# A chain of four graph layers on eight cores: the hand-written orders of steps on all engines are replaced by others

## The chip, the cores and the metric

One Trainium2 chip, all 8 cores. Every core works through two of the 16 graphs and none talks to another. The time is the device time of the slowest core in microseconds (us).

## The reference

Sixteen graphs of N = 512 nodes with D = 256 features, x (16, 512, 256) in float32, and an integer adjacency adj (16, 512, 512) go through four layers:

```python
...
# L0: encoder. bias = where(adj > 0, 0.1 * adj * adjf, -inf)
q, k, v = heads(_ln(x) @ wq + bq), ...          # 8 heads of 32
attn = softmax(q @ k.T / sqrt(32) + bias)
x1 = x + (attn @ v) @ wo + bo
x = x1 + gelu(_ln(x1) @ w1 + b1) @ w2 + b2      # 256 -> 1024 -> 256
# L1: 8 masked heads without an MLP
x = _ln(x + softmax(mask(q @ k.T * scale)) @ v @ Wo + bo)
# L2: one masked head of 256
x = layer_norm(x + softmax(mask(x @ Wq @ (x @ Wk).T / 16)) @ (x @ Wv) @ Wo + bo)
# L3: mean over the neighbours with each of 4 labels, then a GRU step
agg = einsum('dbmn,bnh->bmdh', weight_of_label, x)
out = relu(agg @ Wd.T + bd)
r, z = sigmoid(out @ Wri.T + x @ Wrh.T + b), sigmoid(out @ Wzi.T + x @ Wzh.T + b)
n = tanh(out @ Wni.T + bni + r * (x @ Wnh.T + bnh))
return _ln((1 - z) * n + z * x)
...
```

(condensed from the reference's four functions)

## The kernel before

**Stages.** A core's two graphs are 0 and 1. In the step names `kind.i@g` of the first phase, the encoder phase, g = 0 and 1 are layer L0 of the two graphs, and g = 2 and 3 are layer L1 of the same two; the steps of L2 and the first maps of L3 of graph 0 carry `@2` as well. In the second phase, the graph phase, g is the graph again, and it holds L2 of graph 1 and L3 of both.

**Orders.** `ORDERS` (from line 81 on) writes out, for each phase and each of the five instruction streams (pe is TensorE, act ScalarE, dve VectorE, pool GpSimd, sp SyncE, which issues all transfers), the list of its steps. `steps_of` (line 73) reads a list, and `encoder_phase` and `graph_phase` run through it once per engine and issue each step's instructions with semaphore waits for what the step reads and for the buffers that it overwrites. An engine takes its steps strictly in the order of its list, so a step whose input is late holds up all behind it. Nothing else sets the order: no planner runs when the kernel is built.

**Products.** Dense products are made of float32 parts: each operand is split into a high and a low part, and `product` (lines 298 to 303) adds three matmuls. So beside a step that makes a high part (ScalarE's `whi`, `fhia`, `qhi`, GpSimd's `hi`) stands one on VectorE that makes the low part by a subtraction (`wlo`, `floa`, `qlo`, `lo` L1137, `flo` L1620, `maplo`). Their results share two PSUM banks (`RING = 2`): a dense step may start only when the one two before it was read.

**Attention of eight heads.** For a graph 32 tiles of 128 queries are worked off, tile i with `score.i` (TensorE, one 128x512 matmul, L711), `row.i` (VectorE, adds the bias or mask and takes the row's extreme, L1071), `exp.i` (ScalarE, L887), `turn.i` (TensorE, four transposes, L718), `copy.i` (VectorE L1079 or ScalarE L893, in turns) and per four tiles `mix` (TensorE, L731). `score.i` multiplies a stacked operand: four heads' q and k parts, moved by `stack0.h@g` and `stack1.h@g` (SP, L600, for heads 0 to 3 and 4 to 7) into partitions of their own, each step four transfers of 128 KB. They wait for `qhi` and `qlo` of both q and k (for `stack0`, `qlo.1@g`), and for g > 0 also for the last score that read the place. `score.3@g` is the first reader of head 3, `score.18@g` of `stack1.2@g`.

**Around it.** `stats1`, `rstd1` (GpSimd) and `norm1` (L1051) normalise, `turna` (L691) transposes to features, `linea`/`lineb` scale and shift, `qk` and `v` are the projections; `spread` and `project` the output projection, `x1` the residual; `turnb`, `up.0` to `up.7`, `gelu`, `hi`, `lo`, `down.0` to `down.3`, `sum` the MLP. GpSimd's `res` (L633) and `addb2` (L637) add bias rows to the residual (128x1024), `mlpw.0` to `3` (L656/658) split w1 and w2 in halves, `nextsplit` (L662/664) and `thirdsplit` (L669/671) split the later layers' weights. SP's `firstw.0` to `5` load wq, wk, wv, wo, w1, w2 of L0, `nextw` those of L1, `thirdw` and `wdw` those of L2 and L3. `warm.n` (L704; in the graph phase L1382) are `WARM[n]` transposes of the identity, two instructions each, that compute nothing that is read: `WARM = (18, 14, 3, 5, 8, 5, 8)`.

**Graph phase.** `label.0` to `15` (TensorE, L1470 to 1474) sum neighbours per label from `map` products, `count` and `mean` (VectorE, L1644 to 1654) divide and add up; `score`, `row`, `exp`, `turn`, `mix`, `x1`, `stats`, `norm`, `turnout`, `flo` finish L2 of graph 1; `gate.0` to `7` the GRU's products, `sigmoid`, `tanh` (ScalarE), `reset` (L1665), `candin` (L1670), `change` (L1675), `new` (L1679) the GRU on VectorE; `turnn` (TensorE, L1508) transposes the result, and `stats3`, `centre`, `rstd3` (GpSimd), `norm3` (L1698) normalise it before `store`. GpSimd's `latesplit.0` to `5` (L1363/1365) split the six gate weights, its `res.0@1` (L1350) adds a bias row, its `keep` (L1373) multiplies the old state by z. `gatebias` (VectorE, L1624) adds two bias columns, twice.

```python
    for step in orders[engine].split():
        kind, _, place = step.partition(".")
...
                        for n, part in enumerate((src[:, 0::2], src[:, 0::3], src[:, 1:3], src[:, 1::2])):
                            sp.dma_start(stack[b][HD * n:HD * (n + 1), :, i].bitcast(F32), part)\
                                .then_inc(stacked[b][i], 16)
```

## Time and profile before

| | |
|---|---|
| median of 3 runs | 414.59 us (414.18 to 414.65) |
| the profiled execution: own time | 413.71 us |
| its span (slowest core, 0) | 411.9 us |
| spans of cores 0 to 7 | 411.9, 405.3, 409.6, 405.6, 406.3, 410.7, 411.1, 405.3 |
| busy, core 0: TensorE | 383.2 us (93%) |
| VectorE, ScalarE, GpSimd | 302.4 (73%), 250.5 (61%), 90.8 (22%) |
| mean granted TensorE clock, cores 0 to 7 | 0.979, 0.987, 0.982, 0.987, 0.985, 0.979, 0.979, 0.985 |

A span runs from the first to the last instruction of a core; the own time is that of the whole profiled execution, 1.8 us more. Timelines give the start and the duration of an instruction or of a run of like ones, and in brackets how long the engine stood idle before it and what released it. The clock is the share of full speed that the chip granted to TensorE.

### The profile page before, as it was taken

To read this page: it belongs to the slowest core of one execution; us is meant where nothing else is said; L and a number is where in the kernel's file an instruction comes from. 1 tells how busy PE (TensorE), PEld (TensorE's weight loads), DVE (VectorE), ACT (ScalarE), POOL (GpSimd) and SP (SyncE) were. 2 spreads that over 40 slices of the span, in tenths; PEclk is the share of its full clock that TensorE was granted. 3 is DMA by queue.
4 is the path that set the end of the run, shared out by engine and by line. 5 is a ranking of instruction groups with operands and counts; after the bars stand their busy time and mean duration, and the time that the engine had idled before them with its cause. 6 is when DMAs were issued, how large, how long until landed. Compare 5 with 4: busy or idle time off the path is not lost. (4 is left out here: it accounts for less than half of the span.)

```text
span 411.9 us, 9038 instructions; the slowest of 8 cores (405.3 to 411.9 us)
## 1 busy us (share of the span) xinstructions
PE 383.2 (93%) x3274; PEld 331.6 (80%) x3274; DVE 302.4 (73%) x688; ACT 250.5 (61%) x512; POOL 90.8 (22%) x93
## 2 busy tenths in 40 slices
PE   7999997999999999999999999996989999999961
PEld 6888886778998878789889888984978988888851
DVE  3899987896477697775779978877476885355595
ACT  2489997878977678976888878752323241312120
POOL 1100191056710012552600110011085100021031
PEclk9999999999999999999999999999899999999995
DMA  6897957800000685020365500000780000000011
GB/s 177 242 203 184 230 132 155 221 1 2 2 2 2 154 206 128 2 77 28 77 143 128 119 2 0 3 2 2 186 275 0 2 0 2 2 0 2 0 52 51
DMA packets 21899, 32.85 MB, mean 80 GB/s; under 512 B 2784, under 2 KB 10464, under 8 KB 21856
## 3 DMA queue, kind: packets, MB, share of 16 engines
q1 hardware_dynamic: 21856, 32.28, 31.2%
q8 instruction: 27, 0.44, 0.4%
q14 instruction: 16, 0.13, 0.1%
HBM read 14.44 MB, written 1.05 MB: 38 GB/s over the span
## 5 line engine op out<-in xcount | busy, mean ns | idle before, releaser
L887 ACT ACTIVATE encoder_prob<-encoder_prob,encoder_low 128x512 f32<-128x512 f32 x128 | 91.4, 718 | 5.3 <-DVE encoder_low L1071 4.7
L718 PE MATMUL encoder_turn_bank<-shared_ident,encoder_prob 128*128 128x128 f32 x512 | 74.3, 276 | 1.2 <-ACT encoder_prob L887 0.6
L718 PEld LDWEIGHTS encoder_turn_bank<-shared_ident,encoder_prob 128*128 128x128 f32 x512 | 60.4, 141 | 12.6 <-issue 3.6
L893 ACT ACTIVATE encoder_probT<-encoder_turn_bank 128x512 f32<-128x512 f32 x80 | 47.0, 592 | 21.5 <-PE encoder_turn_bank L718 20.4
L711 PE MATMUL encoder_score_bank<-encoder_stack 128*128 128x512 f32 x128 | 52.6, 450 | 3.0 <-DMA encoder_stack<-shared_parts 2.2
L1071 DVE CUSTOM_DVE_ANT_0 encoder_prob<-encoder_score_bank,shared_bias_arrived 128x512 f32<-128x512 f32 x64 | 42.3, 684 | 9.2 <-PE encoder_turn_bank L718 4.8
L1071 DVE CUSTOM_DVE_ANT_0 encoder_prob<-encoder_score_bank,shared_no_edge 128x512 f32<-128x512 f32 x64 | 42.6, 683 | 6.7 <-PE encoder_turn_bank L718 3.6
L1079 DVE COPY encoder_probT<-encoder_turn_bank 128x512 f32<-128x512 f32 x48 | 32.9, 685 | 4.8 <-PE encoder_turn_bank L718 4.7
L731 PE MATMUL encoder_mix_bank<-encoder_probT,encoder_value 128*32 128x128 f32 x1024 | 33.8, 275 | 0.0
L731 PEld LDWEIGHTS encoder_mix_bank<-encoder_probT,encoder_value 128*32 128x32 f32 x1024 | 26.3, 109 | 5.6 <-issue 5.2
L711 PEld LDWEIGHTS encoder_score_bank<-encoder_stack 128*128 128x128 f32 x128 | 22.6, 190 | 8.1 <-DMA encoder_stack<-shared_parts 2.7
L887 ACT ACTIVATION_READ_ACCUMULATOR encoder_prob<-encoder_prob,encoder_low 128x1 f32 x128 | 24.6, 192 | 0.0
L608 POOL TENSOR_SCALAR encoder_veps<-encoder_mean_var 128x4 f32<-128x4 f32 x6 | 1.5, 253 | 97.6 <-DVE encoder_mean_var L1045 97.6
L1137 DVE TENSOR_TENSOR encoder_hidden<-shared_gelu,encoder_hidden 128x512 fp32r<-128x512 f32 x16 | 16.1, 1029 | 5.9 <-POOL encoder_hidden L685 5.9
L301 PE MATMUL encoder_dense<-shared_w2h,encoder_hidden 128*128 128x256 f32 x64 | 18.5, 289 | 1.0 <-issue 1.0
L303 PE MATMUL encoder_dense<-shared_w2l,encoder_hidden 128*128 128x256 f32 x64 | 18.0, 282 | 0.0
L302 PE MATMUL encoder_dense<-shared_w2h,encoder_hidden 128*128 128x256 f32 x64 | 18.0, 281 | 0.0
L1373 POOL TENSOR_TENSOR shared_xres<-shared_xres,graph_prob 128x512 f32<-128x512 f32 x4 | 6.5, 1634 | 49.2 <-ACT graph_prob L1559 49.2
L1471 PE MATMUL graph_bank<-shared_feats,graph_probT 128*128 128x258 f32 x64 | 15.5, 286 | 2.0 <-DVE shared_bias_arrived L1654 2.0
L685 POOL CAST encoder_hidden<-shared_gelu 128x512 fp32r<-128x512 f32 x16 | 10.2, 651 | 30.9 <-ACT shared_gelu L958 20.9
L1550 ACT ACTIVATE graph_mapped_hi<-graph_bank 128x512 fp32r<-128x512 f32 x8 | 4.7, 599 | 20.2 <-PE graph_bank L303 20.2
L704 PE MATMUL encoder_mix_bank<-shared_ident 128*128 128x128 f32 x112 | 15.5, 299 | 1.6 <-POOL shared_ident L619 1.6
(373 smaller groups left out, 1058.0 us busy)
## 6 DMA issues: line engine op xcount, KB each, us to landing
encoder_stack<-shared_parts SPq DMA_DIRECT2D x64, 128.0 KB, 2.4
encoder_stack<-shared_adj SPq DMA_DIRECT2D x48, 128.0 KB, 3.2
encoder_stack<-encoder_hidden SPq DMA_DIRECT2D x16, 128.0 KB, 3.3
shared_xres<-x SPq DMA_DIRECT2D x4, 256.0 KB, 4.1
shared_gelu<-adj SPq DMA_DIRECT2D x1, 1024.0 KB, 11.3
shared_adj_arrived<-adj SPq DMA_DIRECT2D x1, 1024.0 KB, 15.7
shared_w1l_arrived<-L_gnn_w SPq DMA_DIRECT2D x1, 1024.0 KB, 8.3
shared_w2l_arrived<-L_gnn_w SPq DMA_DIRECT2D x1, 1024.0 KB, 11.9
```

The costliest lines, as they stand in the source:

```text
L301: pe.matmul(out, lh, rh, start=first, stop=False)
L302: pe.matmul(out, ll, rh, start=False, stop=False)
L303: return pe.matmul(out, lh, rl, start=False, stop=last)
L704: pe.matmul(mix_bank[:, 0, 0:P], ident[:], ident[:], start=True, stop=True)
L711: pe.matmul(score_bank[:, n % SCORES], stack[b][:, 0, h, q * P:(q + 1) * P], stack[b][:, 1, h], start=True, stop=True).then_inc(scores, 1)
L718: mm = pe.transpose(turn_bank[:, n % 2, b * P:(b + 1) * P], prob[:, n % PROBS, b * P:(b + 1) * P], ident[:])
L731: mm = pe.matmul(mix_bank[HD * h:HD * (h + 1), 0, q * P:(q + 1) * P], value[s][:, t, HD * (GH * b + h):HD * (GH * b + h + 1)], probT[:, qu ...
L887: act.activation(prob[:, n % PROBS], prob[:, n % PROBS], ACT.Exp, bias=low[s][:, column(i):column(i) + 1], scale=-1.0, accum_out=total[s][ ...
L893: act.activation(probT[:, n // GH % 2, n % GH], turn_bank[:, n % 2], ACT.Copy)\
L1071: dve.tensor_tensor_reduce(prob[:, n % PROBS], score_bank[:, n % SCORES], (bias if g < GRAPHS else no_edge)[s][:, q], -HEAD_SCALE, 3e38, A ...
L1079: dve.tensor_copy(probT[:, n // GH % 2, n % GH], turn_bank[:, n % 2]).then_inc(copied_dve, 1)
L1137: dve.tensor_tensor(hidden[:, 1, i % 4], gelu[:, i % 4], hidden[:, 0, i % 4].bitcast(F32), ALU.subtract).then_inc(hid_lo.of(g), 1)
```

## The change

Only the lists in `ORDERS` change. Every engine runs the same steps as before, each once, with the same instructions, tiles, waits and sizes; functions, buffers and `WARM` stay. All lists are rewritten more or less; the diff below shows the places of which the prediction speaks, in the order encoder phase (pe, dve, pool, sp), graph phase (pe, dve, pool, sp). What is left out moves single rows, exponentials, copies, scores and turns of the attention past each other by a few places, and the ScalarE lists in the same way (`whi.3@0` from behind `val.0@0` to behind `copy.6@0`; `whi.1@0` ahead of `linea.0@0`; in the tail `tanh.0@1` ahead of `sigmoid.2@1`).

```diff
...
-            warm.0@0 turna.0@0 turna.1@0 warm.1@0 qk.0@0 qk.1@0 warm.2@0 v.0@0 v.1@0 qk.2@0 qk.3@0 turna.0@1 warm.3@0
-            score.0@0 score.1@0 turna.1@1 warm.4@0 score.2@0 turn.0@0 turn.1@0 v.0@1 score.3@0 score.4@0 score.5@0
...
-            mix.5@0 score.0@1 score.1@1 turn.28@0 turn.29@0 mix.6@0 score.2@1 score.3@1 turn.30@0 turn.31@0 spread.0@0
...
-            turn.30@3 turn.31@3 mix.6@3 mix.7@3 spread.1@3 turnout.0@2 turnout.1@2 warm.6@2 project.0@3 project.1@3
-            map.0@2 map.1@2 map.2@2 map.3@2
+            warm.0@0 warm.1@0 warm.2@0 turna.0@0 turna.1@0 warm.3@0 qk.0@0 qk.1@0 v.0@0 v.1@0 qk.2@0 qk.3@0 turna.0@1
+            turna.1@1 score.0@0 score.1@0 warm.4@0 score.2@0 turn.0@0 turn.1@0 score.3@0 score.4@0 score.5@0 v.0@1
...
+            mix.5@0 turn.28@0 score.0@1 mix.6@0 turn.29@0 score.1@1 score.2@1 turn.30@0 turn.31@0 spread.0@0 score.3@1
+            turn.0@1 score.4@1 mix.7@0 turn.1@1 spread.1@0 score.5@1 turn.2@1 score.6@1 score.7@1 turn.3@1 score.8@1
...
+            mix.6@3 mix.7@3 spread.1@3 turnout.0@2 turnout.1@2 project.0@3 project.1@3 map.0@2 map.1@2 map.2@2 map.3@2
+            warm.6@2
...
-            stats1.0@0 stats1.1@0 stats1.0@1 norm1.0@0 linea.1@0 wlo.0@0 floa.0@0 floa.1@0 wlo.1@0 stats1.1@1 wlo.2@0
-            mask.0@1 qlo.0@0 qlo.1@0 norm1.0@1 noedge.0@0 mask.0@0 qlo.2@0 noedge.0@1 edge.0@0 qlo.3@0 row.0@0 row.1@0
...
-            copy.9@0 row.13@0 row.14@0 row.15@0 row.16@0 copy.12@0 wlo.3@0 row.17@0 row.18@0 copy.14@0 row.19@0
-            qlo.0@1 row.20@0 copy.17@0 row.21@0 qlo.1@1 row.22@0 copy.19@0 row.23@0 row.24@0 row.25@0 row.26@0 qlo.2@1
...
-            row.13@2 lo.2@1 row.14@2 lo.3@1 row.15@2 copy.12@2 sum.0@1 row.16@2 sum.1@1 row.17@2 row.18@2 copy.14@2
...
+            stats1.0@0 stats1.1@0 norm1.0@0 wlo.0@0 linea.1@0 floa.0@0 wlo.1@0 floa.1@0 wlo.2@0 stats1.0@1 stats1.1@1
+            qlo.0@0 qlo.1@0 mask.0@1 norm1.0@1 noedge.0@0 mask.0@0 qlo.2@0 qlo.3@0 noedge.0@1 edge.0@0 row.0@0 row.1@0
...
+            copy.9@0 row.13@0 row.14@0 qlo.0@1 row.15@0 copy.12@0 row.16@0 wlo.3@0 row.17@0 row.18@0 copy.14@0
+            row.19@0 qlo.1@1 row.20@0 row.21@0 copy.17@0 row.22@0 copy.19@0 row.23@0 row.24@0 qlo.2@1 row.25@0
...
+            row.12@2 lo.2@1 lo.3@1 copy.9@2 row.13@2 sum.0@1 row.14@2 copy.12@2 row.15@2 row.16@2 sum.1@1 row.17@2
...
-            ident.0@0 rstd1.0@0 rstd1.0@1 mlpw.0@0 mlpw.1@0 res.0@0 mlpw.2@0 rstd2.0@0 addb2.0@0 res.0@1 hi.0@0
-            nextsplit.0@2 hi.1@0 hi.2@0 nextsplit.1@2 hi.3@0 mlpw.3@0 nextsplit.2@2 hi.4@0 hi.5@0 hi.6@0 hi.7@0
-            rstd2.0@1 hi.0@1 hi.1@1 hi.2@1 hi.3@1 res.0@2 addb2.0@1 hi.4@1 hi.5@1 nextsplit.3@2 hi.6@1 hi.7@1
-            thirdsplit.0@2 res.0@3 thirdsplit.1@2 thirdsplit.2@2 thirdsplit.3@2 rstd2.0@2 res2.0@2 rstd3.0@2 ones.0@2
-            rstd2.0@3
+            ident.0@0 rstd1.0@0 rstd1.0@1 mlpw.0@0 res.0@0 mlpw.1@0 rstd2.0@0 mlpw.2@0 res.0@1 mlpw.3@0 hi.0@0 hi.1@0
+            hi.2@0 hi.3@0 nextsplit.0@2 nextsplit.1@2 addb2.0@0 hi.4@0 hi.5@0 nextsplit.2@2 hi.6@0 hi.7@0 rstd2.0@1
+            hi.0@1 hi.1@1 hi.2@1 addb2.0@1 hi.3@1 hi.4@1 hi.5@1 hi.6@1 hi.7@1 thirdsplit.0@2 res.0@2 thirdsplit.1@2
+            thirdsplit.2@2 nextsplit.3@2 res.0@3 thirdsplit.3@2 rstd2.0@2 res2.0@2 rstd3.0@2 ones.0@2 rstd2.0@3
...
-            loadadj.0@0 firstw.3@0 stack0.0@0 stack0.1@0 stack0.2@0 stack0.3@0 stack1.0@0 stack1.1@0 rows.0@0
-            stack1.2@0 stack1.3@0 firstw.4@0 firstw.5@0 stack0.0@1 stack0.1@1 stack0.2@1 stack0.3@1 stack1.0@1
-            nextw.2@2 stack1.1@1 nextw.0@2 nextw.1@2 stack1.2@1 stack1.3@1 stack0.0@2 stack0.1@2 stack0.2@2 stack0.3@2
-            stack1.0@2 loadrows.0@2 stack1.1@2 stack1.2@2 nextw.3@2 stack1.3@2 thirdw.0@2 thirdw.1@2 thirdw.2@2
...
+            loadadj.0@0 stack0.0@0 stack0.1@0 stack0.2@0 stack0.3@0 stack1.0@0 stack1.1@0 firstw.3@0 nextw.2@2
+            stack1.2@0 rows.0@0 stack1.3@0 firstw.4@0 stack0.0@1 stack0.1@1 stack0.2@1 stack0.3@1 nextw.0@2 stack1.0@1
+            stack1.1@1 stack1.2@1 nextw.1@2 firstw.5@0 stack1.3@1 stack0.0@2 stack0.1@2 stack0.2@2 stack0.3@2
+            stack1.0@2 stack1.1@2 stack1.2@2 stack1.3@2 thirdw.0@2 loadrows.0@2 nextw.3@2 thirdw.1@2 thirdw.2@2
...
-            turnx.0@1 turnx.1@1 warm.5@0 value.0@1 query.0@1 value.1@1 query.1@1 label.0@0 label.1@0 label.2@0
-            score.0@1 label.3@0 score.1@1 label.4@0 label.5@0 turn.0@1 label.6@0 label.7@0 score.2@1 turn.1@1
-            score.3@1 mix.0@1 turn.2@1 map.4@0 mix.1@1 map.5@0 map.6@0 turn.3@1 mix.2@1 map.7@0 mix.3@1 label.8@0
+            turnx.0@1 turnx.1@1 warm.5@0 value.0@1 query.0@1 value.1@1 query.1@1 label.0@0 label.1@0 score.0@1
+            label.2@0 score.1@1 label.3@0 turn.0@1 score.2@1 score.3@1 turn.1@1 label.4@0 label.5@0 label.6@0
+            label.7@0 turn.2@1 mix.0@1 map.4@0 map.5@0 turn.3@1 mix.1@1 map.6@0 mix.2@1 map.7@0 mix.3@1 label.8@0
...
-            turn3.0@1 turn3.1@1 gate.6@0 gate.7@0 gate.0@1 gate.1@1 gate.2@1 turnn.0@0 gate.3@1 turnn.1@0 gate.4@1
+            turn3.0@1 turn3.1@1 gate.6@0 gate.7@0 gate.0@1 gate.1@1 turnn.0@0 gate.2@1 gate.3@1 turnn.1@0 gate.4@1
...
-            featslo.0@1 featslo.1@1 qlo.0@1 mask.0@0 mask.1@0 vlo.0@1 qlo.1@1 wdlo.0@0 row.0@1 count.0@0 mean.0@0
-            gatebias.0@0 vlo.1@1 mean.1@0 mean.2@0 mean.3@0 row.1@1 copylo.0@1 row.2@1 count.1@0 copylo.1@1 row.3@1
-            mean.4@0 mean.5@0 inv.0@1 mean.6@0 mean.7@0 x1.0@1 copylo.2@1 x1.1@1 mask.2@0 maplo.4@0 mask.3@0
...
-            reset.0@1 candin.0@1 stats3.0@0 centre.0@0 stats3.1@0 centre.1@0 norm3.0@0 norm3.1@0 reset.1@1 change.0@1
-            candin.1@1 new.0@1 change.1@1 new.1@1 stats3.0@1 stats3.1@1 centre.0@1 centre.1@1 norm3.0@1 norm3.1@1
+            featslo.0@1 featslo.1@1 mask.0@0 qlo.0@1 vlo.0@1 qlo.1@1 row.0@1 mask.1@0 vlo.1@1 row.1@1 count.0@0
+            mean.0@0 mean.1@0 copylo.0@1 row.2@1 row.3@1 mean.2@0 wdlo.0@0 mean.3@0 copylo.1@1 count.1@0 mean.4@0
+            gatebias.0@0 mask.2@0 mean.5@0 inv.0@1 copylo.2@1 x1.0@1 mask.3@0 mean.6@0 mean.7@0 x1.1@1 maplo.4@0
...
+            stats3.0@0 reset.0@1 candin.0@1 centre.0@0 stats3.1@0 change.0@1 centre.1@0 norm3.0@0 new.0@1 reset.1@1
+            candin.1@1 change.1@1 new.1@1 norm3.1@0 stats3.0@1 stats3.1@1 centre.0@1 centre.1@1 norm3.0@1 norm3.1@1
...
-            latesplit.0@0 res.0@1 latesplit.1@0 latesplit.2@0 latesplit.3@0 latesplit.4@0 ones.0@1 latesplit.5@0
-            rstd.0@1 keep.0@0 keep.1@0 rstd3.0@0 keep.0@1 keep.1@1 rstd3.0@1
+            res.0@1 latesplit.0@0 ones.0@1 rstd.0@1 latesplit.1@0 latesplit.2@0 latesplit.3@0 latesplit.4@0
+            latesplit.5@0 keep.0@0 keep.1@0 keep.0@1 rstd3.0@0 keep.1@1 rstd3.0@1
...
-            loadadj.0@0 latew.0@0 latew.1@0 vectors.0@0 latew.2@0 latew.3@0 latew.4@0 latew.5@0 latew.6@0 loadadj.0@1
+            loadadj.0@0 latew.0@0 vectors.0@0 latew.1@0 latew.2@0 latew.3@0 loadadj.0@1 latew.4@0 latew.5@0 latew.6@0
...
```

In words, where a line is hard to read: `warm.1@0` and `warm.2@0` move ahead of `turna.0@0`; `score.3@1` moves behind `turn.30@0`, `turn.31@0` and `spread.0@0`; `v.0@1` and `v.1@1` move behind `score.5@0` and `turn.3@0`; `warm.6@2` moves to the end of the phase. On SP `firstw.3@0` (wo) moves from ahead of the first stack steps to behind `stack1.1@0`, `nextw.2@2` ahead of `stack1.2@0`, `nextw.0@2` ahead of `stack1.0@1`, `firstw.5@0` (w2) from ahead of `stack0.0@1` to behind `stack1.2@1`.

## Rows read from the trace of the kernel before

**Rows 1.** The page's first line: the span and its range over the cores.

```profile
span 411.9 us, 9038 instructions; the slowest of 8 cores (405.3 to 411.9 us)
```

**Rows 2.** Windows: us, busy (count) of each engine, PEclk, DMA share, GB/s; cores 0, 1, 0.

```profile
60.00:80.00 20.00, 17.09 (x198) 13.98 (x189) 14.35 (x37) 16.19 (x37) 2.86 (x2) 0.91 0.79 186
...
60.00:80.00 20.00, 19.21 (x238) 15.93 (x235) 17.95 (x47) 17.52 (x42) 1.21 (x1) 1.00 0.75 184
...
70.00:72.00 2.00, 2.00 (x14) 2.00 (x13) 1.28 (x3) 1.29 (x3) 0.00 (x0) 0.59 0.88 166
```

**Rows 3.** Timeline of TensorE (start us, us, what): cores 0, 0 and 1.

```profile
69.53 0.50 PE L711 MATMUL encoder_score_bank<-encoder_stack 128*128 128x512 f32 x1 [2.07 <-DMA encoder_stack<-shared_parts]
...
84.40 0.47 PE L711 MATMUL encoder_score_bank<-encoder_stack 128*128 128x512 f32 x1
...
80.12 0.48 PE L711 MATMUL encoder_score_bank<-encoder_stack 128*128 128x512 f32 x1
```

**Rows 4.** Timeline of SP's queue, core 0, 18 to 66 us.

```profile
18.74 10.50 SPq L600 DMA_DIRECT2D encoder_stack<-shared_parts  x16
...
54.00 11.76 SPq L600 DMA_DIRECT2D encoder_stack<-shared_parts  x16
```

**Rows 5.** Timeline of TensorE, core 0, 0 to 32 us.

```profile
1.55 6.16 PE L704 MATMUL encoder_mix_bank<-shared_ident 128*128 128x128 f32 x36 [1.55 <-POOL shared_ident L619]
9.24 1.10 PE L691 MATMUL encoder_dense<-shared_ident,encoder_norm 128*128 128x128 f32 x8 [1.52 <-DVE encoder_norm L1051]
10.18 3.29 PE L704 MATMUL encoder_mix_bank<-shared_ident 128*128 128x128 f32 x28
13.91 0.47 PE L301 MATMUL encoder_dense<-shared_feats,encoder_wqh 128*128 128x512 f32 x1 [0.44 <-DVE encoder_wkl L1059]
...
31.67 0.63 PE L711 MATMUL encoder_score_bank<-encoder_stack 128*128 128x512 f32 x2
```

**Rows 6.** Window of core 0, 30 to 54 us, columns as in rows 2.

```profile
30.00:54.00 24.00, 24.00 (x237) 20.15 (x236) 23.21 (x59) 23.36 (x56) 3.78 (x3) 1.00 0.79 192
```

**Rows 7.** Timeline of GpSimd, core 0, 60 to 97 us.

```profile
60.55 2.39 POOL L658 TENSOR_TENSOR shared_w2l<-shared_w2l_arrived,shared_w2h 128x1024 fp32r<-128x1024 f32 x1
...
84.59 1.02 POOL L611 TENSOR_TENSOR encoder_rstd<-encoder_veps,shared_power 128x4 f32<-128x4 f32 x1
...
96.27 0.61 POOL L685 CAST encoder_hidden<-shared_gelu 128x512 fp32r<-128x512 f32 x1 [4.32 <-ACT shared_gelu L958]
```

**Rows 8.** The page's DMA issues: two loads of 1 MB, us to landing.

```profile
shared_adj_arrived<-adj SPq DMA_DIRECT2D x1, 1024.0 KB, 15.7
...
shared_w2l_arrived<-L_gnn_w SPq DMA_DIRECT2D x1, 1024.0 KB, 11.9
```

**Rows 9.** Timelines of GpSimd, VectorE and TensorE, core 0, 165 to 171 us.

```profile
165.12 2.39 POOL L633 TENSOR_TENSOR shared_xres<-shared_xres,shared_adj_arrived 128x1024 f32<-128x1024 f32 x1
...
165.45 2.61 DVE L1137 TENSOR_TENSOR encoder_hidden<-shared_gelu,encoder_hidden 128x512 fp32r<-128x512 f32 x1
...
170.97 0.36 PE L301 MATMUL encoder_dense<-shared_w2h,encoder_hidden 128*128 128x256 f32 x1 [0.97 <-issue]
```

**Rows 10.** Timelines of VectorE and TensorE, core 0, 303 to 307 us.

```profile
303.06 2.31 DVE L1624 TENSOR_TENSOR shared_columns<-shared_columns 128x2 f32<-128x2 f32 x2
...
306.51 0.36 PE L1471 MATMUL graph_bank<-shared_feats,graph_probT 128*128 128x258 f32 x1 [1.97 <-DVE shared_bias_arrived L1654]
```

**Rows 11.** Timelines of GpSimd (301 us) and VectorE (331 us), core 0.

```profile
301.15 1.30 POOL L1365 TENSOR_TENSOR late_wril<-late_wril_arrived,late_wrih 128x512 fp32r<-128x512 f32 x1
...
331.80 0.69 DVE L1620 TENSOR_TENSOR shared_w2l<-shared_xres,shared_w2l 128x512 fp32r<-128x512 f32 x1 [0.45 <-ACT shared_w2l L1545]
```

**Rows 12.** Timelines of VectorE and TensorE, core 0, the tail.

```profile
394.30 3.74 DVE L1698 SCALAR_TENSOR_TENSOR shared_bias_arrived<-shared_bias_arrived,graph_rstd,late_rows 128x256 f32<-128x256 f32 x4 [0.50 <-POOL graph_rstd L1358]
...
406.58 1.66 DVE L1698 SCALAR_TENSOR_TENSOR shared_bias_arrived<-shared_bias_arrived,graph_rstd,late_rows 128x256 f32<-128x256 f32 x4
...
402.12 1.97 PE L1508 MATMUL graph_bank<-shared_ident,graph_prob 128*128 128x128 f32 x8 [3.97 <-DVE graph_prob L1679]
```

191 lines of the change are left out of this document (95 added, 96 removed).

## The prediction

> **What bounds the kernel now.** I began with the spans of the cores, which lie between 405.3 and 411.9 us [rows 1]; one by one they stand in the table above, and cores 0, 2, 5 and 6 are the slow ones (409.6 and more), cores 1, 3, 4 and 7 the fast ones (406.3 at most). As every core does the same work, the slow four must lose time somewhere that the fast four do not, and the slowest core is the time. TensorE is busy for 93% of the span (the table again), so I looked for the places where it stands still.
>
> The windows of 20 us show the two kinds of core part between 60 and 80 us: TensorE works 17.09 us of 20 on core 0, at a mean clock of 0.91, and 19.21 us at full clock on core 1 [rows 2]. Inside it TensorE's timeline has one wait of 2.07 us, ahead of the fourth score of graph 1 (score.3@1), for a transfer into encoder_stack [rows 3]. In the 2 us behind that wait the granted clock is 0.59 [rows 2], between the two levels of 1.2 and 2.4 GHz, so the wait is paid a second time. I took the start of one later step (score.12@1) on both cores: it lies at 84.40 on core 0 and 80.12 on core 1 [rows 3], 4.3 apart, of which 0.5 was there from the start. Stall and clock together cost core 0 about 3.7. The issues of these transfers are one block of 16 from 54.00, 11.76 us long [rows 4]: TensorE asks for the last head just when the block ends.
>
> Three smaller stalls follow. VectorE's lo.2@1 takes 2.61 us beside GpSimd's res.0@2, and the first down projection of graph 1 then starts after 0.97 us of idle time [rows 9]. At 303 us two VectorE operations of 128x2 elements (gatebias) take 2.31 us beside GpSimd's res.0@1, and TensorE waits 1.97 us for a mean queued behind them [rows 10]. In the tail, four norm3 operations of graph 0 take 3.74 us beside GpSimd's keep, where the last four take 1.66, and TensorE's last transposes wait 3.97 us [rows 12].
>
> **The change part by part.** Only orders change, so every busy time stays and each term is a wait that goes, comes or moves.
>
> *Start.* The warm-up blocks 1 and 2 (14 and 3 pairs of matmuls) move ahead of the first transposes. Before, block 0 (36 matmuls) ends at 7.71, the transposes start at 9.24 once norm1 is there, and block 1's 28 matmuls take 3.29 behind them [rows 5]. Now 34 more matmuls stand in front, at 3.29/28 = 0.1175 us each, 4.0 us: turna.0@0 starts at 7.45 + 4.0 = 11.45, 2.2 us late. The first qk product waited for VectorE's linea and wlo, which hang on that transpose; with wlo.0 and wlo.1 drawn forward it starts at about 15.55 instead of 13.91 [rows 5]. The stack's 16 transfers are issued as soon as qlo.1@0 is done, before at 18.74 and for 10.50 us [rows 4], now from about 20.2 to 30.7; the last landed at most 2.4 us behind its issue (29.24 to the fourth score at 31.67, [rows 5]), so that score starts at 32.5 to 33.1. VectorE and ScalarE are 1.9 and 1.7 late in their row steps by then, and from 30 to 54 us both are nearly full, 23.21 and 23.36 us of 24 [rows 6], so nothing of it is won back; whi.3@0 (0.6) now even falls into the full stretch. Cost +1.5 (the 1.64 of qk, a little caught) to +2.4 (1.9 and most of whi.3), on all cores. I take +1.9, VectorE's own lateness, as it is the row steps that pace TensorE there.
>
> *The stack wait.* SP keeps the block of 16 in one piece, but what feeds it moves. qlo.1@1, which releases it, now stands two rows and a copy earlier among VectorE's steps: 2 x 0.61 + 0.6 = 1.85 earlier, which just cancels the start's 1.9. TensorE's score.3@1 goes behind turn.30@0, turn.31@0 and spread.0@0, 1.15 us of work that before came right behind it [rows 3]. The load of w2 (1 MB) leaves the time before this block for behind stack1.2@1. So TensorE asks 1.9 + 1.15 = 3.0 us later for transfers that come at the old time: 2.07 turns into a margin of about 1 us. The gain is 0 (transfers late by as much) to 3.7 on core 0. I take 2.9, as the half-clock part also hid some lateness of ScalarE that will now show. On cores 1, 3, 4 and 7, nothing.
>
> *w2.* Its load comes on SP behind 12 more stack issues of some 0.65 each and two loads of 0.6, from 65.8 on, so at about 74.5. It took 11.9 us from issue to landing before [rows 8], so it lands at about 86. GpSimd's mlpw.2 stands behind rstd2, which ended at 85.61 (84.59 + 1.02, [rows 7]), then come res.0@1, mlpw.3 and hi.0@0: from 86, one mlpw at 3.4 (its second half 2.39, [rows 7]), res at 2.4 and one more mlpw make 95.2, against the 96.27 at which hi.0@0 ran [rows 7]. One us of slack: cost 0, up to 3.3 plus clock if the load is late (second rival). addb2.0@0 goes behind nextsplit.1; its consumer, sum, comes later still: 0. nextw.2@2 goes ahead of stack1.2@0 on SP and waits for v.1@1; what is queued behind it is first read at score.18@0, some 8 us on: 0. mask.0@0 of the graph phase goes before qlo.0@1, behind the adjacency's load, which landed before VectorE came there: 0.
>
> *lo beside res and addb2.* addb2.0@1 moves ahead of hi.3@1 and res.0@2 behind thirdsplit.0, so lo.2@1 (2.61, where such a step with two SBUF operands takes 0.69 alone, [rows 11]) and lo.3@1 behind it run free [rows 9]. down.0@1 is then bound by the steps before it on TensorE; gain 1.15 on all cores (0.5 to 1.2).
>
> *Phase end.* warm.6@2 goes behind map.3@2. The last project comes 0.7 earlier, but the end hangs on VectorE's chain: gain 0.3 (0 to 0.7).
>
> *gatebias.* It moves behind mean.4@0, label.4@0 later on TensorE, and res.0@1 to the head of GpSimd's list: of the 1.97 on core 0 [rows 10] 1.7 goes; on the fast cores, where gatebias ran nearly free, I count 0.25.
>
> *latesplit.* Five of the six now run behind rstd.0@1, beside norm.0@1 and both flo of graph 1, which read two SBUF operands and take 0.69 alone [rows 11]. Bounds: 0, and 1.30 [rows 11] for each of the two, 2.6. I take +0.5: one of the two starts inside such a piece, on the average half way, 0.65, and a little of it is slack.
>
> *Tail.* norm3.0@0 comes before the steps of graph 1 that TensorE waits for, norm3.1@0 behind them and keep.0@1 before rstd3: the 3.74 are halved and its stretch beside keep shrinks, so reset.1@1 and the five steps behind it, which now wait until norm3 ends at 398.04 (394.30 + 3.74, [rows 12]), start about 1 earlier; gate.7@1, done at 398.15 (402.12 - 3.97, [rows 12]), then becomes their bound in part. Gain 0 to 1.1, taken 1.0.
>
> **Sum**, against the profiled execution (own time 413.71, 1.8 above its span of 411.9, and 0.9 under the median of 414.59). Core 0: +1.9 - 2.9 - 1.15 - 0.3 - 1.7 + 0.5 - 1.0 = -4.65, so 407.25. Core 1: +1.9 - 1.15 - 0.3 - 0.25 + 0.5 - 1.0 = -0.3, so 405.0. The slowest is 407.25, own time 409.1, and put to the median 409.95: **410.0 us**.
>
> **Rule against row.** GpSimd's latesplit pieces of 1.30 us [rows 11] meet flo at starts that I cannot place better than by half, and the gatebias row shows that VectorE can be held for the whole of such an operation: 2.31 for two operations on two columns [rows 10], as long as res itself, 2.39 [rows 9]. The Trainium skill (SBUF — State Buffer, Who interferes with whom) says that a VectorE instruction with two SBUF inputs contends with a GpSimd instruction that reads SBUF, and that in its exclusive lock the engine coming second is fully blocked. By that rule this move works against the change, and it is the third rival.
>
> **Rivals.** *Another transfer wait takes the stack's place (0.14).* The block still lasts 11.76 us [rows 4], and the start's delay may be more than qlo's move wins. For it: the whole early chain is within 1 us of the transfers. Against: four cores pass score.3@1 with none. Core 0 then gains 0 instead of 2.9: 412.9. *w2 late (0.15, the slower side).* Place: mlpw.2@0 on GpSimd. It decides from a landing of about 87; the adjacency's load of the same 1 MB took 15.7 us [rows 8], which gives 90.2. mlpw.2 is then 4.6 late, down.0@0 waits about 3.3 on every core, and at the ratio of the stack stall (3.7 lost for a wait of 2.07) that is 5.9: 416. Against: fewer transfers run by 75 us. *latesplit blocks in full (0.10).* Both flo whole: +2.6 instead of +0.5: 412.1. *The orders do not do what they say (0.06):* GpSimd meets other two-operand steps instead, the start costs 2.4 and lo and tail give nothing: 410.0 + 0.5 + 2.15 + 1.5 = 414.1.
>
> **How the numbers follow.** The forecast has 0.55, the rivals 0.14, 0.15, 0.10 and 0.06. A measurement tells about 0.2% from no change, 413.8 to 415.4. Forecast, first and third rival lie below it; I leave 0.04 of them to "same" and 0.02 to "slower" for unseen waits, so faster 0.73, same 0.10 (with the fourth), slower 0.17. Range: with the full 3.7 on the stack the fast cores bound at 405.0 + 1.8 + 0.9 = 407.7, and with a start of 1.5 and latesplit at 0 at 406.8; above, it takes in the first, third and fourth rival and ends just under the slower one, so 0.15 and a little are left out: **406.5 to 415.5**.
>
> **What would show it.** Stack: no wait before score.3@1 on core 0, clock 1.00 from 60 to 80, the eight spans within 2 to 3 us. Start: turna at 11.4, score.3@0 near 32.5. lo.2@1 and lo.3@1 near 0.7. flo.0@1 or flo.1@1 above 1 us. gatebias below 0.5. The last wait before turnn under 3.2. The forecast is wrong if a new TensorE wait over 1 us stands before down.0@0, if the start costs over 3 us, or if the slow cores stay 4 us behind.

## The result, and the profile after

The changed kernel is slower: median 416.99 us against 413.84, ratio 1.008 (95% interval 1.0048 to 1.0112). I had forecast 410.0, with a range of 406.5 to 415.5: it came out above the range, and the other way. The ratios leave out executions of a second, slower state (437.64 us here) that comes now and then, whatever the kernel. The same pair on another chip, in the sixth experiment, gave 1.0132 (1.0054 to 1.0209). The profiled execution took 419.34 us, and its cores (span, mean clock) were:

```profile
core 0: 417.6 us, clock 0.971
core 1: 413.5 us, clock 0.974
core 2: 411.0 us, clock 0.983
...
core 5: 410.7 us, clock 0.983
```

The two kinds of core of before are gone, and another spread has come, 6.9 us wide over the eight cores. To see where, I took the start of the same TensorE step on the same core in both traces; the table gives after less before, in us. A few steps have other neighbours now, so single figures can be off by some tenths.

| step | core 0 | core 1 | core 2 | core 5 |
|---|---|---|---|---|
| score.24@0 (at 55 us before) | +7.4 | +7.1 | +1.5 | +5.2 |
| score.12@1 (81 to 85) | +3.5 | +6.9 | -0.9 | +1.7 |
| turna.0@3 (188 to 193) | +4.5 | +5.8 | +0.8 | +0.7 |
| map.0@2 (274 to 278) | +3.9 | +5.4 | +0.4 | -0.2 |
| label.8@0 (319 to 326) | +2.6 | +6.5 | -0.2 | -1.0 |
| turnout.0@1 (323 to 330) | +5.2 | +9.2 | +2.4 | +1.7 |
| gate.0@0 (339 to 346) | +6.6 | +9.0 | +2.3 | +1.5 |
| turnn.0@1 (396 to 402) | +5.6 | +8.1 | +1.4 | +0.5 |

It reads as a balance. The start loses 1.5 to 7.4 us by core (3.7, 4.5, 1.9 and 3.2 on cores 3, 4, 6 and 7, which the table leaves out). Cores 0, 2, 5 and 6, which had the stack wait, then win 3.9, 2.5, 3.5 and 1.9 back, the others 0.1 at most. The stretch to the maps differs by core, from 1.4 lost (core 2) to 1.9 won (core 5): the lo steps win 1.1 everywhere, and single cores lose at w2, shown below. From map.0@2 to label.8@0 core 0 wins 1.3, cores 2 and 5 win 0.6 and 0.8, and the fast cores lose 0.6 to 1.7. All cores lose 2.6 at one step, turnout.0@1, and cores 0, 3, 6 and 7 another 1.0 to 1.4 behind it. The tail gives back 0.9 to 1.1.

**The start.** Windows of 2 us, core 0 first and then core 2, columns as in rows 2:

```profile
16.00:18.00 2.00, 1.56 (x7) 1.32 (x8) 2.00 (x7) 0.00 (x0) 0.00 (x0) 0.99 0.57 215
18.00:20.00 2.00, 2.00 (x6) 1.54 (x5) 1.42 (x5) 0.69 (x1) 1.16 (x2) 0.50 0.09 34
...
36.00:38.00 2.00, 2.00 (x8) 1.71 (x8) 1.52 (x5) 0.79 (x3) 0.00 (x0) 0.50 0.88 202
...
18.00:20.00 2.00, 1.79 (x15) 1.82 (x16) 1.35 (x3) 0.78 (x2) 0.52 (x1) 1.00 0.00 0
...
36.00:38.00 2.00, 2.00 (x18) 1.92 (x17) 2.00 (x7) 2.00 (x7) 0.00 (x0) 1.00 0.76 207
```

The timeline of TensorE, core 0 and then (last two lines) core 2, shows what stood ahead of each:

```profile
12.39 1.04 PE L690 MATMUL encoder_dense<-shared_ident,encoder_norm 128*128 128x128 f32 x8
13.27 1.28 PE L703 MATMUL encoder_mix_bank<-shared_ident 128*128 128x128 f32 x10
...
16.44 0.47 PE L300 MATMUL encoder_dense<-shared_feats,encoder_wqh 128*128 128x512 f32 x1 [1.89 <-DVE shared_feats L1132]
...
17.92 0.58 PE L300 MATMUL encoder_dense<-shared_feats,encoder_wkh 128*128 128x512 f32 x1
...
35.65 1.65 PE L710 MATMUL encoder_score_bank<-encoder_stack 128*128 128x512 f32 x3 [1.31 <-DMA encoder_stack<-shared_parts]
...
14.91 0.47 PE L300 MATMUL encoder_dense<-shared_feats,encoder_wqh 128*128 128x512 f32 x1 [1.89 <-DVE shared_feats L1132]
...
32.19 0.97 PE L710 MATMUL encoder_score_bank<-encoder_stack 128*128 128x512 f32 x3 [0.52 <-DMA encoder_stack<-shared_parts]
```

Warm-up blocks 0 to 2, 70 matmuls, are spent before turna.0@0 (12.39, or 10.87 on core 2, where [rows 5] have 9.24), and only the 10 of block 3 follow it. So TensorE waits bare for 1.89 us, on all eight cores. The 70 matmuls took 11.01 us on core 0 and 9.48 on core 2, and with them in front that difference too falls on the path. On core 0 the clock then goes to 0.50, the lower level, and qk.1@0 lasts 2.7 us in place of 1.6. qlo.1@0 and the stack transfers that hang on it come later, TensorE waits again ahead of score.3@0 (1.31 us of it shown), and the clock goes to 0.50 a second time. Core 2 has the same waits, the second only 0.52 long, and keeps its clock. By score.24@0 it is 1.5 late, core 0 is 7.4 late. Of the 5.9 between them 1.9 was there at turna.0@0 (3.2 late on core 0, 1.3 on core 2); the other 4.0 are the two falls of the clock and the longer second wait. Six of the eight cores lost their clock behind the first wait; core 7 kept it there and lost it at score.3@0, behind a wait of 0.45 (0.57 from 32 to 36 us).

**The stack wait** is gone on core 0: window and timeline again.

```profile
60.00:80.00 20.00, 19.85 (x259) 16.06 (x257) 17.45 (x46) 19.92 (x49) 7.61 (x4) 1.00 0.72 161
```

```profile
76.40 0.48 PE L710 MATMUL encoder_score_bank<-encoder_stack 128*128 128x512 f32 x1
```

There were 17.09 at 0.91 in [rows 2], and in [rows 3] a wait of 2.07 at this score.

**The loss of 2.6 us at turnout.0@1**, here on core 1: GpSimd's latesplits, VectorE's norm.0@1, and TensorE's next step.

```profile
327.96 0.61 POOL L1362 CAST late_wzih<-late_wzil_arrived 128x512 fp32r<-128x512 f32 x1
328.66 1.29 POOL L1364 TENSOR_TENSOR late_wzil<-late_wzil_arrived,late_wzih 128x512 fp32r<-128x512 f32 x1
...
328.04 4.01 DVE L1615 TENSOR_SCALAR graph_prob<-shared_xres,graph_mean_var,graph_rstd 128x256 f32<-128x256 f32 x4 [1.42 <-POOL graph_rstd L1357]
...
334.27 0.70 DVE L1619 TENSOR_TENSOR shared_w2l<-shared_xres,shared_w2l 128x512 fp32r<-128x512 f32 x1 [0.25 <-ACT shared_w2l L1544]
335.61 1.07 DVE L1619 TENSOR_TENSOR shared_w2l<-shared_xres,shared_w2l 128x512 fp32r<-128x512 f32 x1 [0.63 <-ACT shared_w2l L1544]
...
332.10 1.09 PE L1439 MATMUL graph_bank<-shared_ident,graph_prob 128*128 128x128 f32 x8 [2.62 <-DVE graph_prob L1615]
```

I had looked for the collision at the two flo steps; one of them took 1.07, the other 0.70. The four instructions of norm.0@1 took 4.01, where they take 1.38 alone. They read one big SBUF operand, not two. On cores 3 and 7 one flo took 1.6. The wait of 2.62 is followed by a clock of 0.67 between 334 and 338 us on core 0, which goes with its further 1.4 by gate.0@0; cores 3, 6 and 7 read 0.61, 0.58 and 0.67 between 330 and 334 us and lost 1.0 to 1.4 as well, while the other four stayed at 1.00 and lost nothing more.

**The smaller terms**, on core 0. First GpSimd's addb2.0@1 with VectorE's lo.2@1 beside it, then gatebias, then norm3.0@0 and the last transposes:

```profile
168.40 2.41 POOL L636 TENSOR_TENSOR shared_xres<-shared_xres,encoder_rows 128x1024 f32<-128x1024 f32 x1
...
169.64 1.72 DVE L1136 TENSOR_TENSOR encoder_hidden<-shared_gelu,encoder_hidden 128x512 fp32r<-128x512 f32 x1
...
316.74 0.22 DVE L1623 TENSOR_TENSOR shared_columns<-shared_columns 128x2 f32<-128x2 f32 x2
...
400.22 0.88 DVE L1697 SCALAR_TENSOR_TENSOR shared_bias_arrived<-shared_bias_arrived,graph_rstd,late_rows 128x256 f32<-128x256 f32 x2 [0.39 <-POOL graph_rstd L1357]
...
407.75 1.97 PE L1507 MATMUL graph_bank<-shared_ident,graph_prob 128*128 128x128 f32 x8 [3.03 <-DVE graph_prob L1678]
```

They answer to [rows 9], [rows 10] and [rows 12]: 2.61 to 1.72, 2.31 to 0.22, a wait of 3.97 to 3.03. With gatebias short, the wait ahead of label.5@0 is gone (1.97, 1.02, 1.02 and 1.64 us on cores 0, 2, 5 and 6). On cores 0 and 3 a new one of 0.9 has come ahead of turn.0@1, for VectorE's vlo, so from label.0@0 to label.8@0 core 0 wins 1.1 and not 1.97. What else the table shows there is 0.6 on every core for the warm-up that now stands behind the maps, and a low clock (0.91 from map.0@2 to label.0@0) that core 0 had before and core 1 has after.

**One more, on core 2 alone:** GpSimd's split of w2, VectorE's norm2.0@0 and TensorE.

```profile
84.02 1.04 POOL L655 CAST shared_w2h<-shared_w2l_arrived 128x1024 fp32r<-128x1024 f32 x1 [1.03 <-DMA shared_w2l_arrived<-L_gnn_w]
...
83.38 4.24 DVE L1050 TENSOR_SCALAR encoder_norm<-shared_xres,encoder_mean_var,encoder_rstd 128x256 f32<-128x256 f32 x4
...
87.68 1.09 PE L690 MATMUL encoder_dense<-shared_ident,encoder_norm 128*128 128x128 f32 x8 [2.64 <-DVE encoder_norm L1050]
```

It is the same kind of step as norm.0@1, held as the split starts inside it. On the other seven cores w2 landed at or behind norm2.0@0's end (on core 1 during its last instruction), and none of them was held.

**And the opposite, on core 0,** the slowest core: GpSimd's split of w2 and TensorE's down.0@0.

```profile
94.30 1.04 POOL L655 CAST shared_w2h<-shared_w2l_arrived 128x1024 fp32r<-128x1024 f32 x1 [5.03 <-DMA shared_w2l_arrived<-L_gnn_w]
...
110.23 0.36 PE L300 MATMUL encoder_dense<-shared_w2h,encoder_hidden 128*128 128x256 f32 x1 [0.58 <-DVE encoder_hidden L1136]
```

Here w2 landed 3 us behind norm2.0@0's end. down.0@0 starts 13.1 us behind up.0@0, against 10.9 on the five cores where GpSimd was in time: the late load cost this core 2.1.

### The profile page after: what moved, and what is told of

It is laid out like the page before. It is cut to its first block and busy times, and to the rows that moved or that the text cites. A ratio compares the mean times of both kernels' runs of the same rounds, so it can differ in the third digit from the quotient of the medians.

```text
span 417.6 us, 9038 instructions; the slowest of 8 cores (410.7 to 417.6 us)
## 1 busy us (share of the span) xinstructions
PE 388.7 (93%) x3274; PEld 334.9 (80%) x3274; DVE 300.8 (72%) x688; ACT 250.1 (60%) x512; POOL 90.8 (22%) x93
## 3 DMA queue, kind: packets, MB, share of 16 engines
q1 hardware_dynamic: 21856, 32.28, 30.8%
## 5 line engine op out<-in xcount | busy, mean ns | idle before, releaser
L1078 DVE COPY encoder_probT<-encoder_turn_bank 128x512 f32<-128x512 f32 x48 | 32.9, 684 | 6.9 <-PE encoder_turn_bank L717 6.7
L730 PE MATMUL encoder_mix_bank<-encoder_probT,encoder_value 128*32 128x128 f32 x1024 | 34.2, 275 | 0.0
L1136 DVE TENSOR_TENSOR encoder_hidden<-shared_gelu,encoder_hidden 128x512 fp32r<-128x512 f32 x16 | 13.4, 850 | 8.2 <-POOL encoder_hidden L684 8.1
L703 PEld LDWEIGHTS encoder_mix_bank<-shared_ident 128*128 128x128 f32 x112 | 15.9, 228 | 1.7 <-POOL shared_ident L618 1.5
L1372 POOL TENSOR_TENSOR shared_xres<-shared_xres,graph_prob 128x512 f32<-128x512 f32 x4 | 5.1, 1287 | 52.2 <-ACT graph_prob L1558 52.2
## 6 DMA issues: line engine op xcount, KB each, us to landing
shared_adj_arrived<-adj SPq DMA_DIRECT2D x1, 1024.0 KB, 13.6
```

The lines of the kernel that those rows point to most:

```text
L703: pe.matmul(mix_bank[:, 0, 0:P], ident[:], ident[:], start=True, stop=True)
L730: mm = pe.matmul(mix_bank[HD * h:HD * (h + 1), 0, q * P:(q + 1) * P], value[s][:, t, HD * (GH * b + h):HD * (GH * b + h + 1)], probT[:, qu ...
L1078: dve.tensor_copy(probT[:, n // GH % 2, n % GH], turn_bank[:, n % 2]).then_inc(copied_dve, 1)
L1136: dve.tensor_tensor(hidden[:, 1, i % 4], gelu[:, i % 4], hidden[:, 0, i % 4].bitcast(F32), ALU.subtract).then_inc(hid_lo.of(g), 1)
```

## The experiments

Times on different chips can't be set side by side, so each ratio is to the kernel before on the same chip. Experiments 1 to 4 and 9 to 12 ran on one chip, 5 to 8 on a second, 13 to 15 on a third. On the first and the third the kernel before took 422 to 423 us. Experiment 7 is a profile alone. Theories: **C**, bare waits at the start drop the clock and multiply; **L**, latesplit holds norm.0@1; against them **O**, the start is late by the other engines' orders.

| | kernel | ratio (95%) |
|---|---|---|
| 1 | changed, latesplits early | 1.0049 (1.0003 to 1.0095) |
| 2 | changed, warm-ups back | 1.0003 (0.9970 to 1.0035) |
| 3 | changed, whole start back | 0.9999 (0.9954 to 1.0044) |
| 4 | changed, gaps filled | 424.92 against 422.46 us, no interval |
| 5 | 1 and 2 together | 0.9933 (0.9895 to 0.9970) |
| 6 | changed again | 1.0132 (1.0054 to 1.0209) |
| 8 | before, stack part alone | 1.0045 (1.0013 to 1.0078) |
| 9 | 1 and 3 together | 0.9913 (0.9888 to 0.9938) |
| 10 | 9 with old graph lists | 0.9936 (0.9904 to 0.9968) |
| 11 | 9 with res beside lo | 0.9896 (0.9877 to 0.9915) |
| 12 | before, WARM[1] 2 for 14 | 1.0043 (1.0020 to 1.0066) |
| 13 | 9 with w2 early | 1.0095 (1.0060 to 1.0130) |
| 14 | 13 with a wait | 0.9911 (0.9878 to 0.9944) |
| 15 | 9 with the wait | 0.9910 (0.9880 to 0.9940) |

**1. The latesplits early.**

```diff
-            res.0@1 latesplit.0@0 ones.0@1 rstd.0@1 latesplit.1@0 latesplit.2@0 latesplit.3@0 latesplit.4@0
-            latesplit.5@0 keep.0@0 keep.1@0 keep.0@1 rstd3.0@0 keep.1@1 rstd3.0@1
+            res.0@1 latesplit.0@0 latesplit.1@0 latesplit.2@0 latesplit.3@0 latesplit.4@0 latesplit.5@0 ones.0@1
+            rstd.0@1 keep.0@0 keep.1@0 keep.0@1 rstd3.0@0 keep.1@1 rstd3.0@1
```

> The changed kernel with one list altered: in GpSimd's graph list latesplit.1@0 to latesplit.5@0 go back ahead of ones.0@1 and rstd.0@1 (res.0@1 stays first). Theory L (GpSimd's splits hold VectorE's norm.0@1, and TensorE's turnout.0@1 waits for it): norm.0@1 falls from 4.0 us to about 1.4, the 2.8 us wait ahead of turnout.0@1 to about 0.2, on every core, and flo.1@1 from 1.07 to 0.69; the median falls by 2.6 to 3.0, from 417.0 to about 414.2. Rival (the wait is put down to norm but stands for work that is late anyway): norm short, but turnout.0@1 no earlier, the median within 0.5 of 417.0.

From label.11@0 to turnout.0@1 it was 1.1 to 1.2 us on all cores, against 3.7 in the changed kernel and 3.5 in experiments 2 to 4 on the same chip, where norm.0@1 again took 4.0. L holds. The absolute median missed my number, as the chip granted most cores 0.81 of the clock behind 290 us. Besides, norm2.0@0 was held on cores 1, 5 and 7 (6.2, 4.2 and 2.2 us), and core 1 was the slowest of that execution. The fifth experiment holds the same edit, and its core 1 reads:

```profile
321.79 1.38 DVE L1612 TENSOR_SCALAR graph_prob<-shared_xres,graph_mean_var,graph_rstd 128x256 f32<-128x256 f32 x4 [1.41 <-POOL graph_rstd L1354]
```

```profile
323.23 1.09 PE L1436 MATMUL graph_bank<-shared_ident,graph_prob 128*128 128x128 f32 x8
```

**2 and 3. The warm-ups back; the whole start back.** In 2 only TensorE's first 13 steps:

```diff
-            warm.0@0 warm.1@0 warm.2@0 turna.0@0 turna.1@0 warm.3@0 qk.0@0 qk.1@0 v.0@0 v.1@0 qk.2@0 qk.3@0 turna.0@1
+            warm.0@0 turna.0@0 turna.1@0 warm.1@0 qk.0@0 qk.1@0 warm.2@0 v.0@0 v.1@0 qk.2@0 qk.3@0 turna.0@1 warm.3@0
```

> The changed kernel with only TensorE's first 13 steps in the order of before (turna.0@0 and turna.1@0 right behind warm.0@0, warm.1@0 ahead of qk.0@0, warm.2@0 ahead of v.0@0, warm.3@0 behind turna.0@1). Theory C (the bare wait of 1.9 us ahead of qk.0@0 drops TensorE's clock, which makes qk.1@0, the stack transfers and then score.3@0 late, and a second fall of the clock doubles it): granted clock 1.00 from 14 to 30 us on nearly all cores, qk.0@0 at 14 to 14.5, score.3@0 at 31.5 to 33, and the spread between the cores at score.24@0 falls from 6 us to under 3; median 411 to 413.5. Rival O (the start is late because of the order of VectorE's, SP's and ScalarE's steps): score.3@0 still at 34 to 36 on the worst cores, median 416 to 417.

> The changed kernel with the start of all five encoder lists in the order of before (TensorE's first 35 steps, to score.10@0; ScalarE's first 35; VectorE's first 41; GpSimd's first 3; SP's first 17). Both C and O: the start is that of before, score.3@0 at 31.3 to 31.8 on all cores, clock 1.00 to 48 us. It prices the whole start: if the rest of the change does what was predicted, less the 2.6 of latesplit, the median is 410.5 to 412.5. C says that it is at most 1 us faster than the kernel with only the warm-up blocks put back, O that it is 3 us or more faster.

score.24@0 stands at 54.2 to 56.4 us in 2 and at 54.3 to 55.0 in 3, with score.3@0 at 29.7 to 31.3 and 31.1 to 31.7; in the changed kernel they were 56.7 to 63.0 and 32.2 to 36.1. Moving two blocks of useless work takes nearly the whole loss of the start back, so O falls as its cause. VectorE's and SP's new start orders, which 3 undoes as well, are worth less than 1 us. In 2 the transposes are earlier too, so 2 alone does not part their delay from the clock; 4 and 12 do. My figures for 2 were too late: qk.0@0 came at 12.5 to 13.6, and core 3 still lost its clock, from 24 to 27 us.

**4. The gaps filled.**

```diff
-WARM = (18, 14, 3, 5, 8, 5, 8)
+WARM = (18, 14, 3, 14, 8, 5, 8, 9)
...
-            turna.1@1 score.0@0 score.1@0 warm.4@0 score.2@0 turn.0@0 turn.1@0 score.3@0 score.4@0 score.5@0 v.0@1
+            turna.1@1 score.0@0 score.1@0 warm.4@0 score.2@0 turn.0@0 turn.1@0 warm.7@0 score.3@0 score.4@0 score.5@0 v.0@1
```

> The changed kernel with more idle-time work and nothing taken away: warm.3@0 (behind turna.1@0) has 14 pairs of warm-up matmuls instead of 5, about 2.1 us more, in the 1.9 us gap ahead of qk.0@0, and a new block of 9 pairs (2.1 us) stands ahead of score.3@0. The orders stay. Theory C: TensorE never stands still for long before 40 us, the clock stays at 1.00, qk.1@0 lasts 1.6 instead of 2.7 us, and although TensorE does more work the median falls by 1.5 to 4 us, to 413 to 415.5. Rival O: the added matmuls only take the place of idle time, the worst cores still reach score.8@0 at 42 to 43.5, median 416.5 to 418.5.

Windows and timeline of core 0:

```profile
16.00:18.00 2.00, 2.00 (x10) 1.35 (x8) 1.83 (x8) 0.69 (x1) 0.52 (x2) 1.00 0.26 97
...
36.00:38.00 2.00, 2.00 (x18) 1.93 (x17) 1.91 (x7) 1.70 (x6) 0.00 (x0) 1.00 0.84 190
```

```profile
11.90 3.29 PE L700 MATMUL encoder_mix_bank<-shared_ident 128*128 128x128 f32 x28
15.07 0.47 PE L297 MATMUL encoder_dense<-shared_feats,encoder_wqh 128*128 128x512 f32 x1
```

With 36 more matmuls the clock stays at 1.00 and score.24@0 stands at 57.9 to 58.8 on all cores, a spread of 0.9 us instead of 6. That is C. The filling costs: it is 1.2 to 2.1 later than core 2 of the changed kernel, which had its clock without it. The median lies 0.6% above the kernel before and 2.5 us above experiment 2. It has no interval, and the changed kernel itself was not run on this chip, so the expected fall of 1.5 to 4 us can't be read off it.

**12. A bare gap in the kernel before** (`WARM[1]` 2 instead of 14, nothing else).

> The kernel before, orders and all, with WARM[1] cut from 14 to 2, so that 12 pairs of warm-up matmuls (2.8 us) are missing behind turna.1@0 and TensorE stands idle there for about 3 us; nothing that is computed changes. Theory C: the clock falls to 0.5 behind the gap on most cores, qk.1@0 lasts 2.7 us instead of 1.6, score.3@0 comes 1 to 3 us later on those cores, ratio 1.002 to 1.010. Rival (an idle gap costs only itself, and here it replaces useless work): score.3@0 where it was, ratio 0.998 to 1.001.

TensorE's row and window on core 0:

```profile
13.78 0.47 PE L298 MATMUL encoder_dense<-shared_feats,encoder_wqh 128*128 128x512 f32 x1 [3.12 <-DVE encoder_wkl L1056]
```

```profile
16.00:18.00 2.00, 2.00 (x6) 1.61 (x5) 0.86 (x2) 0.48 (x1) 0.98 (x1) 0.50 0.53 191
```

Less work, and slower: qk.0@0 starts where it did, the clock falls, and score.3@0 comes at 32.7 to 34.2 us on six cores (30.8 to 32.9 in the two profiles of the kernel before). On cores 3 and 4, which had the same 3.12 us of gap but a qk product at full pace, it is at 31.7 and 31.9. This shows C without any of the change.

**5 and 6. Both undone, and the control.**

> The changed kernel with two of its parts undone: the warm-up blocks among TensorE's first 13 steps (as in the second experiment) and GpSimd's latesplits ahead of rstd.0@1 (as in the first). If the two losses are separate, their gains add: score.24@0 at 54 to 56.5 on all cores, label.11@0 to turnout.0@1 in 1.1 us instead of 3.7, and what is left of the change (the stack wait gone, lo beside res gone, the tail) makes it faster than the kernel before by 0.8 to 1.5%, ratio 0.985 to 0.992. Rival (the gain of one part is given back by a wait that the other had hidden, or by a lower clock in the graph phase, as the chip of the first experiments granted 0.81 from 300 us on): ratio 0.995 to 1.002.

> The changed kernel as it is, as a control beside the others on this chip: ratio to the kernel before 1.005 to 1.011, score.24@0 between 56 and 63 us over the cores, and 3.7 us between label.11@0 and turnout.0@1.

0.9933 against 1.0132 on one chip: without these two parts the change is a gain, though both ratios lie a little above what I had expected. On this one chip score.24@0 stands at 53.8 to 57.2 us in 5 and at 56.8 to 61.4 in 6. Seven spans lay at 404.0 to 405.2, one (core 0) at 407.0. There TensorE waited 1.43 us ahead of score.3@0, v.0@1 having moved behind it, and the clock fell.

**7. The kernel before, profiled there.**

> The kernel before as it is, for its profile on this chip: if the low clock behind 300 us belongs to the chip and not to the order, it stands here too, at 0.81 on most cores. Otherwise the clock there is 1.00 and it is the changed order that draws it. The wait of 1.7 to 2.3 us ahead of score.3@1 is there on some cores either way.

Its own time was 411.18, the clock between 300 and 320 us 1.00, and the stack wait was plain on two cores (0 and 5) rather than four. No core lost its clock behind the stack wait this time. The low clock behind 290 us was not there; it was on the chip of experiment 12, whose orders are those of before, and the kernel before had mean clocks of 0.93 on most cores there. So it belongs to that chip's state and not to an order.

**8. The stack part alone.**

```diff
-            mix.5@0 score.0@1 score.1@1 turn.28@0 turn.29@0 mix.6@0 score.2@1 score.3@1 turn.30@0 turn.31@0 spread.0@0
+            mix.5@0 score.0@1 score.1@1 turn.28@0 turn.29@0 mix.6@0 score.2@1 turn.30@0 turn.31@0 spread.0@0 score.3@1
```

Besides, firstw.5@0 goes behind stack1.2@1, mlpw.2@0 behind rstd2.0@0 and addb2.0@0 behind nextsplit.1@2, with nothing else of the change.

> The kernel before with the stack part of the change alone: SP's firstw.5@0 (w2) behind stack1.2@1, TensorE's score.3@1 behind turn.30@0, turn.31@0 and spread.0@0, and on GpSimd mlpw.2@0 behind rstd2.0@0 and addb2.0@0 behind nextsplit.1@2, so that the later load has its time. As I predicted: the wait ahead of score.3@1 goes on all cores and with it 3 to 3.7 us on the cores that had it; the spans of the cores come within 2 us of each other, ratio 0.990 to 0.994. Rival (the block of 16 issues still ends too late, since qlo.1@1 keeps its old place here): a wait of 0.5 to 1.2 us is left on the same cores, without a low clock behind it, ratio 0.993 to 0.998.

GpSimd and TensorE on core 0:

```profile
87.33 1.04 POOL L652 CAST shared_w2h<-shared_w2l_arrived 128x1024 fp32r<-128x1024 f32 x1 [5.40 <-DMA shared_w2l_arrived<-L_gnn_w]
...
102.14 0.61 POOL L681 CAST encoder_hidden<-shared_gelu 128x512 fp32r<-128x512 f32 x1
```

```profile
104.38 0.36 PE L297 MATMUL encoder_dense<-shared_w2h,encoder_hidden 128*128 128x256 f32 x1 [2.44 <-issue]
```

The stack wait went (0.4 us left at most), but down.0@0 now comes 2.1 to 2.7 us later behind up.0@0 on all cores: GpSimd waited 5.40 us for w2, and hi.3@0, behind two nextsplits and addb2, ran at 102.14. It is the mechanism of my slower rival, at less than its price. The changed kernel escapes it, since there mlpw.3 and all four hi steps stand ahead of the nextsplits. My expectation missed both ways.

**9, 10, 11. The best of both, and two parts taken out of it.** Experiment 9 is the start of 3 with the latesplits of 1.

> The changed kernel with the start of all five encoder lists and GpSimd's latesplits in the order of before: the third and the first experiment together. The fifth experiment (only the warm-up blocks and the latesplits back) left one core of eight at 407.0 against 404.0 to 405.2, by a wait ahead of score.3@0 and a low clock behind it; with v.0@1 again ahead of score.3@0 that wait is filled. If the clock is the cause: score.24@0 at 54 to 55.2 on all cores, all spans within 2 us of each other at 404 to 406, ratio 0.984 to 0.990, better than the fifth experiment. Rival (the fifth's slow core is chance of the graph phase, not of the start): ratio 0.991 to 0.996 as there.

score.24@0 at 53.9 to 55.2, spans 415.4 to 417.0: uniform, as expected, but the ratio is 0.9913, in the rival's range and not better than 5 beyond its interval. From 3 to 9 only the latesplits differ: 0.9999 to 0.9913, or 3.6 us.

> The kernel of the ninth experiment with all graph lists of before: it prices the graph part of the change without its latesplits. As predicted: gatebias is again held by res.0@1 (label.5@0 waits 0.3 to 2 us) and the wait ahead of turnn.0@1 is again 4.1 instead of 3.2 with norm3 at 3.7: 1.2 to 2.5 us slower than the ninth, ratio 0.990 to 0.994. Rival (the tail's gain is given back in the last transposes and norm3.1@0): within 0.5 of the ninth.

1.0023 of the ninth, intervals overlapping: inconclusive. Gatebias was held again on seven cores (0.7 to 2.5 us) and label.5@0 waited up to 2.1. But norm3 took 2.7 and not 3.7, and the wait ahead of turnn.0@1 was 3.06, against 3.03 in the ninth and not 4.1. With most cores at 0.81 in this phase,

```profile
300.00:400.00 100.00, 99.74 (x535) 88.90 (x533) 58.98 (x125) 24.68 (x42) 18.38 (x19) 0.81 0.02 8
```

(core 0 of the ninth), TensorE is slower against the others, and waits that were on the path at full clock are partly covered.

> The kernel of the ninth experiment with GpSimd's res.0@2 and addb2.0@1 again between hi.3@1 and hi.4@1 (and SP's loadrows.0@2 at its old place, which res needs). As predicted: lo.2@1 or lo.3@1 is held for 2.3 to 2.6 us again and down.0@1 starts 1.0 to 1.3 us later relative to up.0@1 (13.4 us behind it in the ninth, 14.6 here); ratio 0.003 above the ninth's. Rival (the order of the other steps around it hides the wait): down.0@1 within 0.3 of 13.4, same ratio.

```diff
-            hi.0@1 hi.1@1 hi.2@1 addb2.0@1 hi.3@1 hi.4@1 hi.5@1 hi.6@1 hi.7@1 thirdsplit.0@2 res.0@2 thirdsplit.1@2
+            hi.0@1 hi.1@1 hi.2@1 hi.3@1 res.0@2 addb2.0@1 hi.4@1 hi.5@1 hi.6@1 hi.7@1 thirdsplit.0@2 thirdsplit.1@2
```

lo.3@1 was held to 2.87 us again, yet down.0@1 stayed 13.4 to 13.5 us behind up.0@1, and the ratio was no worse (0.9896). The rival stands: in the changed order lo.3@1 ends 2.0 us before down.0@1 starts (core 0 of the ninth), and with the collision back still 1.4 before; in the kernel before it was 0.1. Cores 3 and 7, though, lost 6 us ahead of up.0@0, with norm2.0@0 at 6.23 us and w2 landing at 80.8 to 81.1, just as norm2 began.

**13, 14, 15. Where the late w2 lands.** 13 puts `firstw.5@0` behind `stack0.3@1`; 14 and 15 add to GpSimd's mlpw:

```diff
                         pool.wait_ge(first_loaded[key], 16)
+                        if i == 2:
+                            normed.wait(pool, g, 2 * NT)
```

> The ninth experiment's kernel with SP's load of w2 (firstw.5@0) right behind stack0.3@1, so that it lands some 5 to 10 us sooner, before rstd2.0@0 is over at 80.6. Theory N (GpSimd's split of w2 holds VectorE's norm2.0@0 when it starts before or inside it): mlpw.2@0 starts at rstd2.0@0's end, norm2.0@0 takes 4 to 6.3 us on all or nearly all cores, turnb.0@0 is preceded by a wait of 3 to 5 us, up.0@0 comes at 92 to 95 instead of 88.1 to 89.4; the earlier load makes the kernel SLOWER, ratio 1.000 to 1.006 against 0.991. Rival (an accident of the transfers: a later load is the loss): norm2.0@0 1.38, up.0@0 at 88 to 89.5, ratio 0.991 or less.

> The kernel of the thirteenth experiment with one wait added: GpSimd's mlpw.2@0 waits for norm2.0@0 as well as for w2. Theory N: the loss of the thirteenth is gone on all cores, norm2.0@0 1.38 us, up.0@0 at 88 to 89.5, down.0@0 at 99 to 100.5; ratio 0.988 to 0.991. Rival: as the thirteenth.

> The ninth experiment's kernel with the same added wait and w2's load where the change has it. Theory N: no core of any profile shows norm2.0@0 above 1.5 us; as the ninth's profile happened to have none, its stages stay the same, up.0@0 at 88 to 89.5; the ratio is the ninth's or a little better, 0.986 to 0.991, since single executions no longer lose 3 to 6 us on one core. Rival (the wait delays the split on cores where w2 has landed early and costs a wait ahead of down.0@0): down.0@0 more than 11.2 us behind up.0@0 on several cores, ratio 0.992 to 0.995.

Core 0 of 13, GpSimd and VectorE, then TensorE; then VectorE on core 0 of 14:

```profile
80.44 1.04 POOL L652 CAST shared_w2h<-shared_w2l_arrived 128x1024 fp32r<-128x1024 f32 x1
81.56 2.36 POOL L654 TENSOR_TENSOR shared_w2l<-shared_w2l_arrived,shared_w2h 128x1024 fp32r<-128x1024 f32 x1
83.87 2.39 POOL L629 TENSOR_TENSOR shared_xres<-shared_xres,encoder_rows 128x1024 f32<-128x1024 f32 x1
...
80.86 6.58 DVE L1047 TENSOR_SCALAR encoder_norm<-shared_xres,encoder_mean_var,encoder_rstd 128x256 f32<-128x256 f32 x4
```

```profile
87.50 1.97 PE L687 MATMUL encoder_dense<-shared_ident,encoder_norm 128*128 128x128 f32 x8 [4.98 <-DVE encoder_norm L1047]
```

```profile
80.25 1.38 DVE L1049 TENSOR_SCALAR encoder_norm<-shared_xres,encoder_mean_var,encoder_rstd 128x256 f32<-128x256 f32 x4
```

In 13 it is 6.6 us on all eight cores, and the kernel is 0.95% slower than before with a load that lands at 67 to 74 us instead of 82 to 86; with one wait it is 0.89% faster. Both the hold and the loss are a little larger than I had expected. A weight that comes earlier made the kernel 7.4 us slower (426.01 against 418.62), and an added wait took all of it back. In 15 no core shows norm2.0@0 above 1.4; its ratio is that of 9. In the profile of 9 no core was held either; that w2 lands late enough in most of its executions is what I take from the equal ratios, and not shown.

## Why the prediction was wrong

**The start, +1.9: the delay right, the clock left out, and so the bounds wrong.** turna.0@0 at 10.9 and a lateness of 1.5 by score.24@0 is what core 2 did. The others lost 1.9 to 7.4, core 0 the most, where I had allowed 2.4 at most. The step that failed is "I take +1.9, VectorE's own lateness": I moved 34 matmuls as if they only took time. What they did before was stand in TensorE's gap behind turna, and I never asked what the engine would do in that gap without them. I had the price of a bare wait in hand ([rows 2, 3]: 2.07 us cost 3.7) and used it only for the wait that went and for the w2 rival. 2, 4 and 12 show it. (The rows that I read as score.12@1, 84.40 and 80.12, are score.11@1; score.12@1 is at 85.11 and 80.83, as far apart.)

**latesplit, +0.5: the second step that failed.** The third rival had the direction and I gave it 0.10. The sum took the wrong steps: I priced flo and not norm.0@1, named in the same sentence, which takes 1.38 alone and reads one big operand. It cost 2.6 at turnout.0@1 on every core, by chance the figure at which I had priced that rival, and 4.0 by gate.0@0 on core 0, where the clock fell behind it. The Trainium skill (SBUF — State Buffer, Who interferes with whom) states that tensor_scalar can enter a 2-port mode, and that the shared pair is then held for the whole instruction. The trace agrees with that rule: four pieces behind GpSimd's of 0.61 to 1.29 us took 4.01.

**The stack wait, -2.9: right in size** (1.9 to 3.9 on cores 0, 2, 5 and 6), and the first rival stayed away. But that the wait "is paid a second time" was true of cores 0 and 5 alone. On core 2 of the kernel before the same wait was longer and the clock stayed:

```profile
69.22 0.51 PE L711 MATMUL encoder_score_bank<-encoder_stack 128*128 128x512 f32 x1 [2.20 <-DMA encoder_stack<-shared_parts]
...
70.00:72.00 2.00, 2.00 (x19) 1.81 (x17) 1.69 (x5) 1.80 (x5) 0.00 (x0) 1.00 0.69 132
```

So the trace of before already showed that a bare wait costs its length on one core and nearly twice that on another.

**w2, 0: right on five cores, wrong on the slowest, and incomplete.** It landed at 84 to 94 us, later than my 86 on seven cores. On cores 3 and 6 that cost 0.2 and 0.5, and on core 0, where it landed last, 2.1: the second rival in part. And I asked whether GpSimd would be late and not whom it would hold when on time. Norm2.0@0 is the answer (13 and 14): 2.6 on core 2.

**lo, -1.15:** down.0@1 came 1.1 to 1.2 us sooner behind up.0@1, once the 0.47 of two scores moved behind it is taken off 1.6. The reason was wrong: not the distance from res and addb2 (11), but lo.2 and lo.3 being earlier. **Phase end, -0.3:** +0.3; the warm-up at the end only moved the same time. **gatebias, -1.7:** the wait of 1.97 went on core 0, but a new one of 0.9 ahead of turn.0@1 left 1.1 of it. **Tail, -1.0:** -0.9 to -1.1 at full clock, right. **The sum:** core 2, with its clock kept at the start, was +1.4, with a wait of 2.62 at latesplit and one of 2.64 at norm2.0@0 in it; core 0, with two falls of its clock at the start, one behind turnout.0@1 and the late w2, was +5.7. What stays open is why the same bare wait of 1.89 us drops the clock on one core and not on the next. Cores 2 and 7, which kept it, had the earliest transposes (10.87 and 11.06), and so had the one core that kept it in 6 (11.07); but in 12 no such order shows.

## What to carry to other kernels

A step that computes nothing may be holding the clock, so before moving warm-up work, name the gap it fills, and price that gap once at its length and once at what the trace shows a bare wait to cost. Before moving a GpSimd step, list each VectorE step that it can meet, those with one large SBUF operand too, and which stands right before TensorE. And a later transfer moves the engine that consumes it: if the consumer can hold another engine, tie it by a wait to that engine's step as well as to the landing.

## What the runs showed of the hardware that I had not expected

On the two chips of experiments 1 to 4, 9 to 12 and 13 to 15 most cores were granted 0.81 of the clock from about 290 us to the end, whatever the order, and the kernel before took 422 to 423 us. Single cores were spared; one of experiment 11 read

```profile
300.00:390.00 90.00, 89.10 (x535) 77.72 (x533) 57.48 (x122) 23.91 (x40) 15.98 (x16) 1.00 0.01 4
```

and ended at 403.9 us beside neighbours at 416. Four instructions of 0.34 us each can be stretched to 6.6 us in all by a GpSimd that has no pause between its own: norm2.0@0 in 13 stood through a cast, a subtraction and res, 5.8 us of work.
